# Sparse attention layers of two images: one image's preparation issued among the other's attention steps

## What was changed

Layers and images become six halves (layer 0 image 0, layer 0 image 1, layer 1 image 0, ...). Attention goes through the six halves in one run of 1308 steps. The preparation of a half is cut into beats; that of the first half is done alone, and every other one is issued between the attention steps of the half before it, on all four engines by one common agenda. Each half has its own search (with half the columns) and its own gather, by pieces of at most 512 places. PSUM is divided anew: two banks of scores (two steps ahead), two of sums, two for maxima and outputs, one for the search, one for the projections, and the gather uses the last two in turn. Tiles that shared SBUF now have their own.

```diff
-KV_ITEMS = [(s, b, t) for s in SCALES for b in range(B) for t in range(0, s.NT, 2)]
-Q_ITEMS = [(s, b, c) for s in SCALES for b in range(B) for c in range(s.NC)]
+HALVES = LAYERS * B
+KV_ITEMS = [(s, t) for s in SCALES for t in range(0, s.NT, 2)]
+Q_ITEMS = [(s, c) for s in SCALES for c in range(s.NC)]
+ITEMS = len(KV_ITEMS) + len(Q_ITEMS)
-SLOTS = 4
-LEAD = 3
-E_SLOTS = 4
+E_SLOTS = 8
+BEAT_PIECES = 4
+SCORE_BEAT, SEARCH_BEAT = 4, 8
+RANK_BEAT = SEARCH_BEAT + len(BITS)
+HOT_BEAT = RANK_BEAT + 2
+GATHER_BEAT = HOT_BEAT + 1
+BEATS = GATHER_BEAT + len(GATHER_BEATS)
+FIRST_ITEM_BEAT = 4
+LEAD = 2
+SCORES, SUMS, WORK, SMALL, WIDE_BANK = 0, 2, 4, 6, 7
 def agenda():
...
+    for h in range(1, HALVES):
+        first = (h - 1) * HALF_ROUNDS
+        begin = 2 * (ROUND_STEP[first] + OUTPUT_STEP) + 1
+        end = 2 * (ROUND_STEP[first + HALF_ROUNDS - 1] - TURN_STEPS)
+        due += [("beat", h, begin + k * (end - begin) // BEATS) for k in range(BEATS)]
+    due.sort(key=lambda event: event[2])
     return due
...
         @block.tensor
...
+            def prep(h):
+                if h:
+                    pe.wait_ge(gather_kept, h * GATHER_ITEMS)
+                chain = mean_scores(h)
+                search = select()
+                hot = gather(h)
+                for k in range(BEATS):
+                    if k < SEARCH_BEAT - 1:
+                        next(chain)
+                    elif k < GATHER_BEAT:
+                        next(search)
+                    else:
+                        next(hot)
+                    if 0 <= k - FIRST_ITEM_BEAT < ITEMS:
+                        projection(h, k - FIRST_ITEM_BEAT)
+                    yield
...
             def scores(m):
-                    if base + m >= SLOTS:
-                        pe.wait_ge(probs_ready, base + m - SLOTS + 1)
+                if m >= 2:
+                    pe.wait_ge(probs_ready, m - 1)
...
-            for li in range(LAYERS):
-                rest = projections(li)
-                mean_scores(li, rest)
-                select(rest)
-                gather(li)
-                attend(li)
+            preparing = [prep(h) for h in range(HALVES)]
+            for _ in preparing[0]:
+                pass
...
+            def beside(half):
+                while due and due[0][2] <= half:
+                    kind, which, _ = due.pop(0)
...
+                    elif kind == "beat":
+                        next(preparing[which])
+
+            for m in range(len(STEPS)):
+                weigh(m)
+                beside(2 * m)
+                if m + LEAD < len(STEPS):
+                    scores(m + LEAD)
+                beside(2 * m + 1)
...
         @block.scalar
...
+            for step, (n, pair, kt) in enumerate(STEPS):
+                act.wait_ge(scores_ready, step + 1)
+                if step >= 2:
+                    act.wait_ge(probs_used, step - 1)
...
+                if step - 2 in ended:
+                    take_sums(*ended[step - 2])
+                while beats and beats[0][2] < 2 * step:
+                    next(upcoming[beats.pop(0)[1]])
...
         @block.vector
...
                 for i in range(len(BITS)):
-                    feed(dve.tensor_tensor(cmp[:, 0], S2[:], bc(cand[:].bitcast(F32), WIDE, 2), ALU.is_ge))
...
+                    small_done(dve.tensor_scalar(bit_kept[:], small_bank()[:, 0:NG], 0.0, float(BITS[i]),
+                                                 ALU.is_ge, ALU.mult))
                     dve.drain()
                     if i + 1 < len(BITS):
                         dve.tensor_tensor(cand[:], bit_kept[:], best_next[:], ALU.bitwise_or)
                         dve.drain()
+                        compare()
+                        dve.tensor_tensor(best[:], best[:], bit_kept[:], ALU.bitwise_or)
...
+                        yield
```

More of the change, by code:

```diff
@@ L112 @@
[L112 to L120, removed]
+for _s, _c in Q_ITEMS:
+    CHUNK_COLUMN[_s.index, _c] = len(CHUNK_COLUMN)
@@ new lines, with __init__, gather_plan @@
+GATHERS = [(s, hd) for s in SCALES[::-1] for hd in range(HEADS)]
+E_SLOTS = 8
+BEAT_PIECES = 4
+class Piece:
+    def __init__(self, g, item, tile, span, block, first, last):
+        self.g, self.item, self.tile, self.span, self.block = g, item, tile, span, block
+        self.first, self.last = first, last
+def gather_plan():
+    beats, pieces, items = [[]], [], 0
+    for g, (s, hd) in enumerate(GATHERS):
+        for k, (a, e, tiles) in enumerate(s.blocks()):
+            for t, lo, hi in tiles:
+                if len([op for op in beats[-1] if op[0] == "piece"]) == BEAT_PIECES:
+                    beats.append([])
+                beats[-1].append(("piece", len(pieces)))
+                pieces.append(Piece(g, items, t, (lo, hi), (a, e), t == tiles[0][0], t == tiles[-1][0]))
+            items += 1
+            if k == 0 and g:
+                beats[-1].append(("values", g - 1, items))
+                items += 1
+    beats.append([("values", len(GATHERS) - 1, items)])
+    return beats, pieces, items + 1
@@ new lines @@
+GATHER_BEATS, GATHER_PIECES, GATHER_ITEMS = gather_plan()
+SCORE_BEAT, SEARCH_BEAT = 4, 8
[4 more added lines that the diff above has]
+FIRST_ITEM_BEAT = 4
+ROUNDS = []
+for _h in range(HALVES):
+    _small = [(s, c) for s in SCALES[1::-1] for c in range(s.NC)]
+    for _r in range(BIG.NC):
+        ROUNDS.append([(*chunk, _h) for chunk in _small[_r - 1:_r] if _r] + [(BIG, _r, _h)])
+HALF_ROUNDS = BIG.NC
+PARTS = [(s, h % B, c, r, len(ROUNDS[r]) == 2 and n == 0, h) for r, parts in enumerate(ROUNDS)
+         for n, (s, c, h) in enumerate(parts)]
@@ L477, in load_queries @@
                                          part[DH * hd:DH * hd + DH, at:at + s.QC]).then_inc(q_stack_in[r % Q_RING], 16)
-            for li in range(LAYERS):
[L482 to L496, removed]
+            for r in range(Q_AHEAD):
+                load_queries(r)
+            for r, parts in enumerate(ROUND_PARTS):
+                for n in parts:
+                    s, place_ = PARTS[n][0], 0 if PARTS[n][4] else 1
+                    sp.wait_ge(shift_ready, n + 1)
+                    for half in range(2):
+                        sp.dma_start(
+                            query_room(n)[3 * DH + half:3 * DH + half + 1, :].rearrange("o (j p) -> o j p", p=s.P),
+                            shift[0:HEADS * s.QT, place_, half, 0:s.P]).then_inc(shift_in[place_], 16)
+                if r + Q_AHEAD < len(ROUNDS):
+                    load_queries(r + Q_AHEAD)
             sp.wait_ge(layers_done, 1)
@@ new lines, in divide @@
+            def divide(n):
+                s, room = PARTS[n][0], output_room(n)
+                pool.wait_ge(inverted, n + 1)
+                pool.tensor_tensor(O[:, room, 0:s.QC], O[:, room, 0:s.QC], sums[:, room, 0:s.QC],
+                                   ALU.mult).then_inc(divided, 1)
+            for _ in prep(0):
+                pass
+            upcoming = [prep(h) for h in range(HALVES)]
+            for kind, which, _ in agenda():
+                if kind == "beat":
+                    next(upcoming[which])
+                elif kind == "divide":
+                    divide(which)
@@ L583, in _ @@
+            for n in ROUND_PARTS[-1]:
+                divide(n)
             n = 0
@@ new lines, in _ @@
+            for _ in prep(0):
+                pass
+            upcoming = [prep(h) for h in range(HALVES)]
+            beats = [event for event in agenda() if event[0] == "beat"]
+            ended = {LAST_STEP[n][pair]: (n, pair) for n in range(len(PARTS)) for pair in range(2)}
+            for step, (n, pair, kt) in enumerate(STEPS):
+                s, b = PARTS[n][0:2]
+                act.wait_ge(scores_ready, step + 1)
+                if step >= 2:
+                    act.wait_ge(probs_used, step - 1)
+                slot = step % 2
+                rows = s.rows(kt)
+                act.activation(probs[0:rows, slot, :, 0:s.QC],
+                               ps[0:rows, SCORES + slot, 0:2 * s.QC].rearrange("p (j n) -> p j n", j=2), ACT.Exp,
+                               scale=factors[0:rows, b, 2:3]).then_inc(probs_ready, 1)
+                if step - 2 in ended:
+                    take_sums(*ended[step - 2])
+                while beats and beats[0][2] < 2 * step:
+                    next(upcoming[beats.pop(0)[1]])
@@ L683, in _ @@
+            for step in (len(STEPS) - 2, len(STEPS) - 1):
+                if step in ended:
+                    take_sums(*ended[step])
             act.wait_ge(root_in, 2)
@@ L818, in mean_scores @@
-                full(mm)
-            def projections(li):
-                n = li * PARTS_PER_LAYER
-                for s, b, t in KV_ITEMS:
-                    if n >= RING:
-                        pe.wait_ge(high_ready, n + 1 - RING)
+                w = small_bank()
+                by_columns(w[:, 0:NG], key_w_t[:, li, :], qm)
+                by_columns(w[:, NG:2 * NG], key_b_wide[:], qm)
```

(170 more changed lines are left out.)

600 lines of the change are left out of this document (258 added, 342 removed).

## What the kernel has to compute

```python
# x: [2, 128, 48, 48]; SCALES = (4, 2, 1): images of 12x12, 24x24 and 48x48 tokens, 128 channels
def psa(f, qw, qb, kw, kb, vw, vb, ow, ob):          # f: [B, N, 128], 4 heads of 32
    k = int(N * 0.6)
    Q, K, V = (f @ qw + qb), (f @ kw + kb), (f @ vw + vb)            # each split in heads
    scores = jnp.einsum('bhnd,bhmd->bhnm', Q, K) / jnp.sqrt(jnp.float32(d))
    _, idx = jax.lax.top_k(scores.mean(axis=2), k)   # the k keys with the largest mean score
    sV = jnp.take_along_axis(V, idx[..., None], axis=2)
    ss = jnp.take_along_axis(scores, idx[:, :, None, :], axis=3)
    o = jnp.einsum('bhnk,bhkd->bhnd', jax.nn.softmax(ss, axis=-1), sV)
    return o.transpose(0, 2, 1, 3).reshape(B, N, C) @ ow + ob

for si, sc in enumerate(SCALES):
    f = resize and 1x1 convolution of x
    for li in range(3):                              # three layers, each on the result of the last
        f = psa(f, ...)
# then: upsample and fuse the scales, batch norm over both images; causal attention; spectral filters
```

## The kernel as it stood

| what | before |
|---|---|
| median of 3 runs | 2605.03 us (2603.1 to 2709.27) |
| profiled execution, its own time | 2591.88 us |
| its span (slowest core of 2562.3 to 2590.1 us) | 2590.1 us |
| PE busy | 2274.7 us (88%), 39222 matmuls |
| DVE busy | 1809.8 us (70%) |
| ACT busy | 1355.2 us (52%) |
| POOL busy | 322.1 us (12%) |
| exps of layer 1 start | 323.4 to 747.0 us |
| exps of layer 2 start | 1009.3 to 1433.1 us |
| exps of layer 3 start | 1692.0 to 2114.7 us |
| granted clock, mean of the slowest core | 0.873 |

### One profiled run, no edit

One profiled execution on the slowest core, in us unless ns is written; L12 is line 12 of the kernel. 1 busy time (PEld: TensorE's weight loads), 2 busy tenths in 40 slices (PEclk: granted clock), 3 DMA queues, 4 the chain that ended last, 5 costly groups with the idle time before them and its releaser, 6 DMA issues. The chain is left out here.

```text
span 2590.1 us, 89963 instructions; the slowest of 8 cores (2562.3 to 2590.1 us)
## 1 busy us (share of the span) xinstructions
PE 2274.7 (88%) x39222; PEld 1285.0 (50%) x39222; DVE 1809.8 (70%) x3970; ACT 1355.2 (52%) x2302; POOL 322.1 (12%) x383
## 2 busy tenths in 40 slices
PE   1897799999999887999999898799999978689799
PEld 0544355556654443655565544355556643223588
DVE  7457788888834587888887256888888843654763
ACT  0254377777753453777777255367777750112122
POOL 1242100000013310000000142100000000025000
PEclk9657899999985587999999665889999998689899
DMA  2000000000000000000000000000000021000232
GB/s 80 1 2 1 10 17 15 15 11 13 12 2 1 2 7 10 18 15 13 12 13 7 2 2 1 9 15 18 14 12 12 13 54 43 22 1 2 61 92 67
DMA packets 65132, 46.42 MB, mean 18 GB/s; under 512 B 31223, under 2 KB 59386, under 8 KB 64186
## 3 DMA queue, kind: packets, MB, share of 16 engines
q1 hardware_dynamic: 62722, 39.03, 5.9%
q10 hardware_dynamic: 2016, 1.64, 0.2%
HBM read 26.06 MB, written 0.29 MB: 10 GB/s over the span
## 5 line engine op out<-in xcount | busy, mean ns | idle before, releaser
L675 ACT ACTIVATE step_room<-ps,factors 128x512 f32<-128x512 f32 (+4 forms) x1308 | 861.6, 676 | 365.7 <-PE ps L976 339.4
L1482 DVE TENSOR_REDUCE max_parts<-ps 128x1 f32<-128x512 f32 (+3 forms) x1488 | 849.3, 606 | 162.4 <-PE ps L936 144.4
L997 PE MATMUL ps<-step_room,ones 128*32 128x256 f32 (+4 forms) x5232 | 798.2, 376 | 0.0
L993 PE MATMUL ps<-step_room,V 128*32 128x256 f32 (+4 forms) x5232 | 779.8, 375 | 6.0 <-ACT sums L662 2.9
L936 PE MATMUL ps<-K,kv_big 96*32 96x512 f16 (+3 forms) x5760 | 564.6, 365 | 34.1 <-DVE max_parts L1482 16.1
L976 PE MATMUL ps<-kv_big,K 98*32 98x256 f16 (+1 forms) x10368 | 535.1, 272 | 37.3 <-DMA kv_big<-shift 36.2
L976 PEld LDWEIGHTS ps<-kv_big,K 98*32 98x32 f16 x10368 | 298.2, 97 | 253.9 <-DMA kv_big<-shift 61.1
L993 PEld LDWEIGHTS ps<-step_room,V 128*32 128x32 f32 (+3 forms) x5232 | 297.6, 110 | 57.9 <-ACT step_room L675 17.1
L997 PEld LDWEIGHTS ps<-step_room,ones 128*32 128x32 f32 (+3 forms) x5232 | 303.8, 110 | 0.1
L936 PEld LDWEIGHTS ps<-K,kv_big 96*32 96x32 f16 x5760 | 162.6, 94 | 239.8 <-DVE max_parts L1482 144.0
L1471 DVE TENSOR_SCALAR step_room<-places,place 72x128 f16<-72x128 f16 (+12 forms) x624 | 201.0, 380 | 23.8 <-PE ps L912 21.8
(11 more groups left out here) (283 smaller groups left out, 2501.7 us busy)
## 6 DMA issues: line engine op xcount, KB each, us to landing
kv_big<-q_high SPq DMA_DIRECT2D x432, 16.0 KB, 1.8
filt<-in_phi SPq DMA_DIRECT2D x64, 108.0 KB, 2.5
m_in<-in_m_plus SPq DMA_DIRECT2D x16, 256.0 KB, 3.1
m_in<-in_m_minus SPq DMA_DIRECT2D x16, 256.0 KB, 3.3
kv_big<-q_low SPq DMA_DIRECT2D x216, 16.0 KB, 1.8
x<-in_x SPq DMA_DIRECT2D x2, 1152.0 KB, 8.9
kv_big<-q_high SPq DMA_DIRECT2D x144, 12.0 KB, 1.8
up_w<-in_up SPq DMA_DIRECT2D x1, 2304.0 KB
```

Source lines behind the costliest of these rows:

```text
L675: act.activation(probs[0:rows, slot, :, 0:s.QC], ps[0:rows, slot, 0:2 * s.QC].rearrange("p (j n) -> p j n", j=2), ACT.Exp, scale=factors[0 ...
L993: pe.matmul(ps[DH * j:DH * (j + 1), 4 + pair, 0:s.QC], V[s.index][0:rows, b, kt, hd * DH:(hd + 1) * DH], probs[0:rows, slot, j, 0:s.QC], s ...
L997: mm = pe.matmul(ps[64 + DH * j:64 + DH * (j + 1), 4 + pair, 0:s.QC], ones[0:rows, 0:DH], probs[0:rows, slot, j, 0:s.QC], start=kt == 0, s ...
L1482: free(dve.tensor_reduce(max_parts[0:s.P, place_, hd * s.QT + qt, k:k + 1], bank()[0:s.P, 0:size], AX, ALU.max))
```

## Expected

TensorE was taken to bound each half: 300 us plus 10%, 335. Then 170 + 5 x 335 + 222 gives 2067 us against 2021 before, about 40 more: 2640 us forecast, range 2500 to 2760.

## Timing with the edit

The edit cost 4.4% of the run time.

The changed kernel takes 2715.56 us (median of 4 runs, 2713.52 to 2773.98) against 2604.07 us; the ratio is 1.0444, 95% interval 1.0392 to 1.0495: slower by 4.4%. Profiled executions: 2591.88 us before, 2714.89 us after.

The account below looks back on a forecast made before the run.

Parts of the forecast that it names:

- Attention is bound by TensorE, so hidden work isn't free: In attention TensorE is busy 63.13 of 65 us, VectorE 57.17; five of six half preparations hide under nearly full engines.
- The search runs twice as often and its cost per image doubles on TensorE: Six 31-step searches instead of three, still 18 matmuls per count; the second search adds 15 to 20 us on TensorE.
- A half beside attention takes 335 us: Each half with hidden preparation: TensorE 300 us (attention 212, preparation 70, second search 15 to 20), plus 10%.
- 10% for friction: Added to each half because two score banks leave the exp no slack between a projection's evacuations; gives 335 us.
- The first preparation takes 170 us and the last half 222: The ends of the sum: first image prepared alone, 170 us; last attention, 222 us.
- Two score banks leave the exp no slack once a projection's evacuations come between: In attention, two banks instead of four leave the 0.67 us exp no slack beside two evacuations of 0.69 us each.
- Preparation runs at a clock of 0.61 because TensorE waits for short chains: In preparation before the change, TensorE waits for short chains and sits in small matmuls; granted clock 0.61.
- VectorE needs 285 us per half: Per half: 218 steps at 0.85 us are 185; half the one-hots, a whole search and small chains add 100.
- The rivals: Queues overlap well at full clock: 300 us per half, about 2470 us; or every beat adds its latency: over 2750 us.

## Review

### Why the time rose, and why the prediction had the side and not the size

The main cause: splitting the layers by image made each preparation cost 165 us where both images together had cost 262, and laying it beside attention took back only 32 of the 165, because attention leaves TensorE hardly any time (it is busy 206 of the 218 us of a half's attention). The chain from before to after, by the start of the last exp of the layers: the kernel before 2114.7 us; with the split and the new banks but each preparation issued in one piece, without overlap, 2401.8; with the overlap 2241.0. The first step, 287 us more, is -65 for the first exp (258.2 against 323.4), +306 for the preparations between (five of 165.4 against 262 + 259) and +46 for attention (six halves of 219.4 against three layers of 423.4). The overlap gives back 161. Why one image's preparation costs more than half of two: the search with the projections beside it takes 76 us per image alone, where both images took 98, and building the one-hots 42 where both took 75.

Point by point:

- *Attention is bound by TensorE, so hidden work isn't free.* Right, and shown by this: beside attention a preparation adds 112 us of TensorE busy time and 135 us of time. Gather matmuls cut to 32 columns took 10 us of busy time off TensorE and 7 us off each half; one-hots cut to 32 columns took 11 us of busy time off VectorE and nothing off the halves.
- *The search runs twice as often and its cost per image doubles on TensorE.* Right. With the second image's searches left out the halves beside them fell from 353 to 330 us and the kernel from 2715 to about 2649. Three searches are 66 us, more than half of the 111 us lost. A whole search costs 23 us beside attention, about what was allowed: 15 to 20 us for the repeated half, and the first half within the 70 us of the next point.
- *A half beside attention takes 335 us: TensorE 300, and 10% for friction.* This is the step that failed, in the first term of the sum. It took 353: TensorE was busy 318 us and idle 35. The preparation's own work on TensorE had been put at 88 us, by taking the 212 us that TensorE is busy in one for both images, at a clock of 0.6 to 0.7, multiplying by that clock, halving, and adding 18 for the repeated search; it came out at 112. (Attention itself had been put at 212 us, which was its time; busy it was 206.) But busy time does not shrink as a whole when the clock is full. The gather is a quarter of it, 59.2 us for both images, at a mean clock of 0.87 already; for one image beside attention it took 32.2 us, where that rule gives 20. The 18 matmuls of a count take 0.64 us at the lower level and 0.63 at the full one. The other part is work at the lower level, attention's own too, which the sum let run at full clock: 19 to 34 us of each half pass there. Counting half of that time as lost, an estimate, it costs 9 to 17 us in each half. How the 24 us divide between the two is not shown by a run. Five times 18 us (353 less 335) is 90 us too little, and the terms beside it, 10 us too much, leave 80; the measured time is 75 us above the forecast.
- *10% for friction.* 10% of 300 would have been 30, and the sum took 35. TensorE was idle 35 us. That the two agree so closely is luck, as the 10% was no more than a guess.
- *The first preparation takes 170 us and the last half 222.* About right: 164 (from 95 to 258.7 us) and 218.
- *Two score banks leave the exp no slack once a projection's evacuations come between.* Borne out in part. TensorE's matmuls wait 23.0 us for exps in a half with beats and 5.4 in the last, without. One case of it: an exp whose scores had ended at 662.66 us began at 667.04, because ScalarE first stood idle 3.84 us for a projection on TensorE and then evacuated it. The Trainium skill, "TensorE: Matmul & The Clock Gate", section "Architectural detail: the array is 16× 32×32, not 1× 128×128", says that ScalarE and VectorE take their queues strictly in order; the trace agrees, by that exp. Shorter exps help little against such a delay: with each exp cut to one head a half got 10 us shorter with beats and 11 without, and 17.3 us of waiting for exps stayed in a half with beats. What two banks cost by themselves is not shown, as no kernel kept four with the split.
- *Preparation runs at a clock of 0.61 because TensorE waits for short chains.* The reading was wrong in part: in the 65 us read in the preparation of the last layer TensorE was busy 60.6 us, so it hardly waited. Which property of the small matmuls goes with the low clock no run shows.
- *VectorE needs 285 us per half.* Too much: 262 of 353, and not the bound outside the gather. In the gather it is close (110 of 125).
- *The rivals.* One had the queues overlap so well that a half costs TensorE's 300 us, the kernel 2470. They did overlap without much loss (35 us idle of 353), but on 318 us of work. The other had every piece of the preparation add its latency, over 2750; the time stayed below, and only with each preparation in one piece, between attention steps that stood still, did the kernel take 2880 us.

The forecast of 40 us more against 111 measured came of one term, TensorE's work in a preparation, times five. The range, 2500 to 2760, held it.

### What to carry to other kernels

Before two stages are interleaved, ask which engine is idle in the host stage, not which is idle in the guest: a guest that looks idle (TensorE at clock 0.65) is still 83% busy (219 of 262 us), and where both sides need the same engine little is left to hide: here 32 of 165 us, 13 of them the guest's waiting and 18 busy time saved at the higher clock. Do not scale a stage's busy time by its mean clock; take each group of matmuls from a stretch where it ran at the clock expected. Count what the split itself repeats (a serial search with the same number of matmuls for half the columns) and what it takes from shared banks; a version with the split and without the overlap shows both at once. In a sum whose largest term stands five times, spend the effort on that one.

### What the runs showed that I had not expected

- The granted clock falls to its lower level (0.50 over 653 to 663 us) while TensorE is 99% busy, after it had done the float32 matmuls of the mean scores, 4 columns each, between attention steps. From the busy row alone the fall would not have been seen; the clock row has to be read beside it.
- Attention with two score banks and no beats beside it runs at 219.4 us per half against 212 (423.4 for two) with four banks. TensorE's matmuls wait 5.4 us for exps in such a half, where they waited 0.9 in both halves of a layer before, and the exp cut to one head takes the half to 207. That points at the exp's length in a chain over two banks, but other banks and a new order of the steps came with the same change, and no run parts them.
- Spreading the projections made the kernel slower, by some 29 us, with more time at the lower clock (24 to 55 us per half against 19 to 34). Projections alternated between key/value and query ones in it, over a longer stretch.
